# Recurrence of an RWKV layer: hi and lo parts of the values stacked on 64 rows, the bonus on VectorE, context stores from ScalarE's queue

**Profile.** The page is one execution under the profiler, slowest core; times in us unless marked ns, Lnnn a source line. Parts: engine busy times, 40 slices in busy tenths (PEclk is TensorE's granted clock), DMA queues, the critical chain, the costliest instruction groups (busy, mean ns, idle before and its releaser), DMA issues.

```text
span 1859.6 us, 26751 instructions
## 1 busy us (share of the span) xinstructions
PE 1680.1 (90%) x10608; PEld 1297.0 (70%) x10608; DVE 1050.0 (56%) x1788; ACT 716.2 (39%) x1487; POOL 519.3 (28%) x262
## 2 busy tenths in 40 slices
PE   4799999599999999989898877999998779999998
PEld 2678779366666666567787774666655558988998
DVE  3735624577788788756556535777777634322221
ACT  2343442322232233314424325777777623211211
POOL 0513404577877777600000011101000001111111
PEclk7698897699999999989998888999999879999999
DMA  4021222724334333321211214434333340201010
GB/s 161 18 89 38 70 87 75 255 88 138 109 115 140 116 116 107 106 84 52 89 53 36 99 57 127 114 102 118 113 93 92 130 170 1 71 1 71 0 36 18
DMA packets 115042, 165.27 MB, mean 89 GB/s; under 512 B 25072, under 2 KB 95344, under 8 KB 114928
## 3 DMA queue, kind: packets, MB, share of 16 engines
q1 hardware_dynamic: 113120, 162.07, 26.9%
q10 hardware_dynamic: 1808, 1.62, 0.3%
HBM read 106.78 MB, written 56.89 MB: 88 GB/s over the span
## 4 chain that ended last, share of the span: by engine, by line
PE 77%; DVE 9%; DMA 6%; issue 4%; ACT 2%; POOL 2%; SPq 0%; DVEq 0%; ACTq 0%; POOLq 0%
PE ps_all L728 18%; PE ps_all L730 16%; PE ps_all L729 16%; PE ps_all L1052 5%; DMA val_sb<-v_mid 4%; PE ps_all L1041 3%; PE ps_all L1125 3%; PE ps_all L828 2%; PE ps_all L816 2%; PE ps_all L1067 2%; DVE masked_s L1887 2%; PE ps_all L817 1%; PE ps_all L759 1%; DVE ring L1738 1%; DMA res_in<-x_mid 1%
## 5 line engine op out<-in xcount | busy, mean ns | idle before, releaser
L1606 POOL TENSOR_TENSOR ring<-ring,rec_in 128x1600 f32<-128x1600 f32 x64 | 232.6, 3634 | 106.2 <-DVE ring L1738 106.1
L1738 DVE TENSOR_TENSOR_SCAN ring<-rec_in,ps_all 128x400 f32<-128x400 f32 x256 | 238.7, 974 | 8.5
L1887 DVE CUSTOM_DVE_ANT_0 masked_s<-ps_all,mask_r 100x472 f32<-100x472 f32 x256 | 150.9, 646 | 98.0 <-PE ps_all L1041 98.0
L1729 DVE TENSOR_TENSOR ps_all<-rec_in,ps_all 128x792 f32<-128x792 f32 x128 | 124.5, 973 | 113.2 <-ACT ps_all L1273 113.1
L1456 ACT ACTIVATE probs<-masked_s,row_min 100x472 f32<-100x472 f32 x256 | 173.4, 679 | 36.1 <-DVE row_min L1887 35.9
L1641 POOL TENSOR_TENSOR hid_hi<-hid,one 128x400 fp32r<-128x400 f32 x64 | 54.7, 855 | 363.0 <-ACT hid L1525 363.0
L1951 DVE TENSOR_TENSOR hid_lo<-hid,hid_hi 128x400 fp32r<-128x400 f32 x64 | 36.8, 575 | 200.3 <-POOL hid_hi L1641 200.3
L1052 PE MATMUL ps_all<-heads_sb,probs 100*124 100x100 f32 x1024 | 124.4, 262 | 23.2 <-DVE pT L1892 23.0
L1525 ACT ACTIVATE hid<-ps_all,vec 128x400 f32<-128x400 f32 x64 | 38.1, 596 | 258.2 <-PE ps_all L730 258.2
L1052 PEld LDWEIGHTS ps_all<-heads_sb,probs 100*124 100x124 f32 x1024 | 98.8, 143 | 51.8 <-DVE pT L1892 43.5
L1555 POOL TENSOR_TENSOR mixed_raw<-mixed_raw,ext 128x1600 f32<-128x1600 f32 x16 | 68.0, 4280 | 210.1 <-DVE mixed_raw L1692 210.1
(11 more groups left out here) (286 smaller groups left out, 4220.2 us busy)
## 6 DMA issues: line engine op xcount, KB each, us to landing
rec_mid<-rec_out SPq DMA_DIRECT2D x16, 800.0 KB, 3.6
rec_in<-rec_mid SPq DMA_DIRECT2D x16, 800.0 KB, 4.5
v_mid<-v_out SPq DMA_DIRECT2D x48, 248.0 KB
val_sb<-v_mid SPq DMA_DIRECT2D x16, 744.0 KB
k_mid<-k_out SPq DMA_DIRECT2D x64, 182.0 KB, 3.4
key_sb<-k_mid SPq DMA_DIRECT2D x16, 728.0 KB
ctx_raw<-ctxT SPq DMA_DIRECT2D x16, 722.0 KB, 8.2
w_raw<-w_mlp SPq DMA_DIRECT2D x8, 1024.0 KB, 10.2
```

The lines of the kernel that those rows point to most:

```text
L1606: tt(ring[U % RING], ring[U % RING], spread(rec_in[T % CT][:, 2, :], 1, 4), ALU.mult).then_inc(weighed.sem, 1)
L1729: v.tensor_tensor(vals, spread(by_seq(rec_in[ct][:, 0, :])[:, :, 0:LEN - 1], 1, 2), vals, ALU.mult).then_inc(outer_ready.sem, 1)
L1738: last = v.tensor_tensor_scan(ring[U % RING][:, i, :], w, bank[i][:, 0:GT], 0.0, ALU.mult, ALU.add)
L1887: v.tensor_tensor_reduce(masked_s[a][0:LEN, :], bank[a][0:LEN, 0:KEYS], mask_r[s % 2][0:LEN, :], 1.0, MASKED, ALU.add, ALU.min, accum_out= ...
```

**Timings so far.**

| what | value |
|---|---|
| time, median of 3 runs | 1863.73 us (1857.46 to 1867.64) |
| the profiled execution | 1861.4 us, span 1859.6 us |
| busy share of the span | TensorE 90%, VectorE 56%, ScalarE 39%, GpSimd 28% |
| chain that ended last | TensorE 77%, VectorE 9%, DMA 6%, issue 4% |
| DMA from 320 to 345 us, and from 345 to 372 us | 264 and 262 GB/s |
| TensorE's granted clock from 345 to 372 us | 0.50, busy 12.81 us |
| ScalarE's `v_out` copies waiting for an earlier store, 372 to 790 us | 71.8 us in 14 waits |
| TensorE from 790 to 847 us | busy 8.86, 8.50, 7.90 and 9.33 us of 10 each, then 13.25 of 17 |

**Computes.**

```python
w = jnp.exp(-jnp.exp(w)).reshape(B, L, H, S)
r, k, v = ...                      # projections, each (B, L, H, S)
def step(s, inp):
    k_l, v_l, w_l, r_l = inp
    a = k_l[..., :, None] * v_l[..., None, :]
    out = jnp.einsum('bhs,bhst->bht', r_l, faaaa * a + s)
    s_new = a + w_l[..., None] * s
    return (s_new, out)
_, outs = jax.lax.scan(step, s0, (k, v, w, r))
y = group_norm(outs) * g
x = x + y @ Wo.T
xk2, xr2 = mixes of layer_norm(x) and its shift by one token
x = x + sigmoid(xr2 @ fWr.T) * (square(relu(xk2 @ fWk.T)) @ fWv.T)
# cross attention: queries from x, keys and values of context rows and of x
kv = (concatenate([context, x], axis=1) @ kv_w + kv_b)
```

**Modification.** The values of a tile are read a second time from DRAM, so that each group of 32 rows lies twice on 64 rows (`v_dup`). ScalarE rounds them with a sign for each row and cuts out the low rows, and GpSimd adds the two, so that 64 rows hold `hi` and `lo` and one matmul takes the place of two. The bonus is multiplied and added by VectorE instead of by GpSimd and TensorE, and ScalarE's two copies for it go. The context stores are issued by ScalarE, and the values have three buffers instead of two. Memory is laid out anew: the context tiles lie over the weights `w_fv` and `w_q`, and the doubled values over what the projections use. Therefore these weights are loaded behind the last context store, the other channel-mixing weights at tiles 4 to 6, and two sequences' context work, not one, lies in channel mixing. The core of the diff:

```diff
+        w_ctx = [mem.split(n, [P, CT, C]) for n in ("w_ck", "w_cv")]
+        assert mem.word <= w_off_at
+        mem.at(w_fv_at)
+        ctx_s = [mem.split(f"ctx{p}", [P, CT, CTXE]) for p in range(2)]
+        k_out = [sb(f"k_out{m}", [P, CTXE]) for m in range(CT)]
...
             sp.wait_ge(rec_stored.sem, 80 * (GROUPS - 1))
             sp.wait_ge(v_ready.sem, v_ready.at(GROUPS - 1))
-            for ct in range(CT):
+            def load_values(T):
+                g, ct = divmod(T, CT)
+                sp.wait_ge(v_pads_set.sem, v_pads_set.per)
+                if T > 0:
+                    sp.wait_ge(v_lo_set.sem, T)
+                src = rec_mid[1, ct, :, g * GT:(g + 1) * GT - 1].rearrange("(h p r) n -> p r h n", h=HALF, p=2)
+                for p in range(2):
+                    for d in range(2):
+                        row = 64 * p + 32 * d
+                        sp.dma_start(v_dup[row:row + 32, :, 1:GT], src[p]).then_inc(v_in.sem, 16)
+            load_tile(0, 0)
+            load_values(0)
+            for ct in range(1, CT):
                 load_tile(0, ct)
             store_rec(GROUPS - 1)
...
             for m in range(2):
                 sp.dma_start(w_ctx[m][2], rows(w_kv[m])).then_inc(weights_in[5 + m].sem, 16)
-            for s in range(2):
-                load_ctx(s)
-            for n in range(4):
-                sp.dma_start(w_off_s[n][2], rows(w_off[n])).then_inc(weights_in[n].sem, 16)
+            load_ctx(0)
             for T in range(TILES):
+                if T + 1 < TILES:
+                    load_values(T + 1)
+                if T == 0:
+                    load_ctx(1)
+                if 4 <= T < 7:
+                    sp.dma_start(w_off_s[T - 4][2], rows(w_off[T - 4])).then_inc(weights_in[T - 4].sem, 16)
                 if 2 <= T < SEQS:
                     sp.wait_ge(ctx_full.sem, ctx_full.at(T - 2))
                     load_ctx(T)
                 if T > 0:
-                    for m in range(CT):
-                        store_ctx_keys(T - 1, m)
                     store_y(T - 1)
-                    for n in range(3):
-                        store_ctx_values(T - 1, n)
             store_y(TILES - 1)
...
             load_gate(0)
             load_x3(0)
-            for m in range(CT):
-                store_ctx_keys(SEQS - 1, m)
             load_yg(1)
+            load_x3(1)
+            sp.wait_ge(ck_stored.sem, 16 * CT * SEQS)
             for n in range(3):
-                store_ctx_values(SEQS - 1, n)
+                sp.wait_ge(cv_stored[n].sem, 16 * SEQS)
+            sp.dma_start(w_off_s[3][2], rows(w_off[3])).then_inc(weights_in[3].sem, 16)
             sp.dma_start(w_off_s[4][2], rows(w_q)).then_inc(weights_in[4].sem, 16)
-            load_x3(1)
...
-                for i in (2 * h, 2 * h + 1):
-                    rows_i = slice(32 * i, 32 * i + 32)
-                    mm(bank[i][:, 0:GT], pick_r[rows_i, q, :], v_hi2[T % 2][rows_i, :], start=True, stop=False)
-                    last = mm(bank[i][:, 0:GT], pick_r[rows_i, q, :], v_lo2[T % 2][rows_i, :], start=False, stop=True)
+                for j in range(2):
+                    rows_j = slice(64 * j, 64 * j + 64)
+                    last = mm(bank[2 * h + j][:, 0:GT], pick_r[rows_j, q, :], v_pair[T % 2][rows_j, h, :], start=True, stop=True)
                 last.then_inc(vals_full.sem, 1)
...
-                if q == 3:
-                    pe.wait_ge(bonus_ready.sem, T + 1)
-                    for i in range(4):
-                        last = mm(bank[4][32 * i:32 * i + 32, 0:GT], ident[:, 32 * i:32 * i + 32], bonus, start=False, stop=True)
+                    last = mm(bank[4][32 * i:32 * i + 32, 0:GT], window[:, col:col + 32], ring[X % RING][:, i, :], start=q == 0, stop=q == 3)
                 last.then_inc(summed.sem, 1)
             def sum_bonus(T):
                 pe.wait_ge(rk_ready.sem, T + 1)
                 if T > 0:
-                    pe.wait_ge(bonus_out.sem, T)
+                    pe.wait_ge(bonus_ready.sem, T)
                 mm(bank[5][:, 0:GT], f_ones[:, T % CT, :], rk, start=True, stop=True).then_inc(bonus_full.sem, 1)
...
                         spread_values(U, h)
-                        if U >= QUADS:
+                        if QUADS <= U < ALL_UNITS - QUADS:
                             context(U // QUADS - 1, U % QUADS * HALF + h)
...
                 if n is not None:
                     y_project(n)
                     mean_2(n)
                 if g is None:
-                    ctx_values(SEQS - 1, 0, (0, 1, 2, 3))
+                    for i in (1, 2):
+                        ctx_values(SEQS - 2, i, (0, 1, 2, 3))
...
                     var_2(n)
                 if g is None:
-                    for i in (1, 2):
+                    for m in range(CT):
+                        ctx_keys(SEQS - 1, m)
+                    for i in range(3):
                         ctx_values(SEQS - 1, i, (0, 1, 2, 3))
                 if g is not None:
...
-            def keep_y(T):
-                act.wait_ge(summed.sem, QUADS * (T + 1))
-                if T >= 2:
-                    act.wait_ge(y_stored[T % 2].sem, 16 * (T // 2))
-                af(y_out[:, T % 2, :], bank[4][:, 0:GT], ACT.Copy).then_inc(y_ready.sem, 1)
-            def keep_bonus(T):
+            def high_v(T):
+                act.wait_ge(v_in.sem, 16 * 4 * (T + 1))
                 if T > 0:
-                    act.wait_ge(summed.sem, QUADS * T)
-                act.wait_ge(bonus_full.sem, T + 1)
-                af(bonus, bank[5][:, 0:GT], ACT.Copy).then_inc(bonus_out.sem, 1)
-            def high_v(T):
-                act.wait_ge(tile_in[T % CT].sem, 32 * (T // CT) + 32)
-                if T >= 2:
-                    act.wait_ge(vals_full.sem, vals_full.at(QUADS * (T - 1) - 1))
-                af(v_hi2[T % 2][:, 1:GT], rec_in[T % CT][:, 1, 0:GT - 1], ACT.Copy).then_inc(v_hi_set.sem, 1)
+                    act.wait_ge(v_lo_set.sem, T)
+                af(v_hi, v_dup, ACT.Copy, scale=sign).then_inc(v_hi_set.sem, 1)
+                af(v_low, v_dup, ACT.Copy, scale=is_low).then_inc(v_hi_set.sem, 1)
             def split_ctx(s):
...
             def keep_ctx_values(s, n):
-                p, before = n % 2, s if n == 1 else 2 * s + n // 2
-                if before > 0:
-                    act.wait_ge(cv_stored[p].sem, 16 * before)
+                if s > 0:
+                    act.wait_ge(cv_stored[n].sem, 16 * s)
                 act.wait_ge(ctx_full.sem, ctx_full.at(s, CT + n + 1))
                 w = min(KT_W, CTXE - n * KT_W)
-                af(v_out[p][0:w, :], bank[6 + (s * CHUNKS + CT + n) % 2][0:w, :], ACT.Copy).then_inc(ctx_kept.sem, 1)
+                af(v_out[n][0:w, :], bank[6 + (s * CHUNKS + CT + n) % 2][0:w, :], ACT.Copy).then_inc(ctx_kept.sem, 1)
+            def store_ctx(s, i):
+                act.wait_ge(ctx_kept.sem, ctx_kept.at(s, i + 1))
+                if i < CT:
+                    act.dma_start(k_mid[s, :, i, :], k_out[i]).then_inc(ck_stored.sem, 16)
+                else:
+                    act.dma_start(v_mid[s, :, i - CT, :], v_out[i - CT][0:KT_W, :]).then_inc(cv_stored[i - CT].sem, 16)
             def high_ctx_w(m):
...
                     for h in range(HALF):
                         start_states(U, h)
                         slot = q * HALF + h
-                        if T > 0 and slot < CT:
+                        if 0 < T < TILES - 1 and slot < CT:
                             keep_ctx_keys(T - 1, slot)
-                        if T > 0 and slot >= 5:
+                        if 0 < T < TILES - 1 and slot >= 5:
                             keep_ctx_values(T - 1, slot - 5)
+                        if 0 < T < TILES - 1 and slot not in (0, 5):
+                            store_ctx(T - 1, slot - 1 if slot < 5 else slot - 2)
+                        if 1 < T < TILES and slot == 0:
+                            store_ctx(T - 2, CHUNKS - 1)
                     if q == 0 and T + 1 < TILES:
                         high_v(T + 1)
                     if q == 1:
                         split_ctx(T)
-                if q == 2:
-                    if T > 0:
-                        keep_y(T - 1)
-                    if T < TILES:
-                        keep_bonus(T)
...
                         if ct == 0 and g == 0:
-                            await_weights(act, "off", 4)
-                            af(w_off_s[4][0], w_off_s[4][2], ACT.Copy).then_inc(off_hi.sem, 1)
+                            for i in (3, 4):
+                                await_weights(act, "off", i)
+                                af(w_off_s[i][0], w_off_s[i][2], ACT.Copy).then_inc(off_hi.sem, 1)
                         if ct > 0:
                             act.wait_ge(kk_ready.sem, kk_ready.at(g, ct))
...
-                tt(v_lo2[T % 2][:, 1:GT], rec_in[T % CT][:, 1, 0:GT - 1], v_hi2[T % 2][:, 1:GT].bitcast(F32), ALU.subtract).then_inc(v_lo_set.sem, 1)
```

(155 more changed lines are left out.)

**After the run.** Run time went up by 1.6%.

The changed kernel took 1892.38 us (1882.26 to 1900.73) beside 1860.60 us of the kernel before: a ratio of 1.016, 95% interval 1.012 to 1.020. The profiled execution took 1886.4 us, its span is 1884.6 us.

| stage, us | before | after | difference |
|---|---|---|---|
| start to the first store of y | 392.3 | 417.9 | +25.6 |
| first to last store of y | 394.6 | 378.7 | -15.9 |
| last store of y to the memsets ahead of attention | 326.4 | 338.4 | +12.0 |
| attention and MLP | 746.3 | 749.5 | +3.2 |

What follows compares the result with a forecast made beforehand. TensorE was taken to bound a tile of the recurrence, with VectorE nearly a second limit. The terms summed as -34 - 3 + 26 + 11 = 0, giving 1860 us, between 1840 and 1881.

Steps and rivals of the forecast that it cites:

- The late start: Start of the recurrence: loads queued on SyncE behind a memset bring the context weights' low part about 26 us later.
- What a tile gives back: Recurrence: a tile falls from 27.20 to 24.8 us; fourteen tiles give back about 34 us, the last about 3.
- spreading one half: TensorE in a tile: two matmuls take 0.3 us instead of 0.57, saving about 2 us over eight halves.
- The strongest way to a slower kernel: In the tiles: seven store issues hold ScalarE up, VectorE waits, a tile takes 26 us, total 1878 us; slower 0.29.
- The bonus on VectorE: In a tile: two added bonus operations cost VectorE about 1.2 us, bringing it to 23.2 us, nearly a second limit.
- Behind the recurrence: After the recurrence: one sequence's context work, 16 us of TensorE partly in gaps, and a late weight load, together about 11 us.

**Why the prediction was wrong: the loads between the tiles were left out.**

The prediction was 1860 us, no change, from a late start of 26 us, tiles that give back 37, and 11 us behind the recurrence. The changed kernel took 1892.4 us, 1.6% more than before.

**The main cause.** The new order of issue on SyncE's queue costs 34 to 41 us, more than the 31.0 us that the lighter tiles give back where nothing holds them up. At the start the loads of the doubled values wait for the memset that zeroes their first column, at 338.2 us, and tile loads, stores and context weights stand behind them: the first tile of y is stored 25.6 us later than before. With those loads issued behind the stores, and nothing else changed, it was stored 23.4 us earlier again, 3.8 of which lie ahead of the memset and are no doing of the order; that kernel took 1864.8 us. In six tiles of the middle ScalarE waits for transfers, and the tiles lose some 15 us by it; with the three channel-mixing weights loaded at tile 0 instead of one at each of tiles 4, 5 and 6 the recurrence got back 15.1 us and the kernel took 1868.4 us. With both undone it took 1851.9 us, 40.5 less than the changed kernel and 0.994 (0.991 to 0.996) of the kernel before, so the rest of the change is a gain. By stages of the profiles the two are worth 18.8 us from the memset to the first store of y and 15.1 in the tiles.

**The late start: right.** Predicted 26 us for the low part of the context weights, measured 26.5 (364.9 to 391.4 us). The steps were read correctly too: the memset, SyncE's order, and ScalarE waiting for the second tile's values, 26.4 us idle.

**What a tile gives back: the step that failed.** Predicted were 24.8 us for a tile and 37 us in all; from the first to the last store of y the kernel gained 15.9. Two parts are missing. The larger, 15.1 us, is a wait that the prediction put at nothing: the diff put 1 MB loads in front of the context load in the same queue, and I counted only TensorE, VectorE and ScalarE for a tile. In one such tile the context load took 15.65 us to land, 8.2 in the median before. The smaller, about 6 us, is size: with the waits gone the stage gains 31.0 us (394.6 to 363.6), not 37. I took 0.3 us for spreading one half, and it takes 0.38 instead of 0.57, so eight halves save 1.5 us, not 2.1. An undisturbed tile takes 25.1 us, before 27.2, and TensorE is busy in all of it; fourteen times the 0.3 us over the forecast are 4 us, and one late tile of 26.6 us, whose cause stays open, has most of the rest.

**The other engines in the tile.** The strongest way to a slower kernel that was named, ScalarE held up by seven store issues until VectorE starves, with 1878 us, did not come about: in undisturbed tiles TensorE has no idle time, with the stores on ScalarE's queue and 23.3 us of VectorE work in 25.1. The kernel was slower by another way than this one. The bonus on VectorE fits into time that it had free. The Trainium skill, "DMA: Bandwidth & Descriptors", section "Issuing engines are not separate DMA queues", says that transfers issued by different engines run on the same 16 DMA engines and interleave, and that a second issuing engine saves only issue time. The traces do not speak against it: with the stores on the other queue, and the three weights loaded early, the context load landed 9.8 us after its issue in the median, 8.2 before, so it did not become faster; as the value loads now stand in front of it, this is no clean test.

**Behind the recurrence: the right size, in part by luck.** Predicted 11 us, from the context work of one sequence and the late load of a channel-mixing weight; measured 12.0. TensorE's busy time in this stage grew by 9.5 us (282.1 to 291.6). The load itself was in time: it landed 5.4 us after its issue at 865.3 us, and ScalarE rounded the weight only at 878.0. What was late is an order of work: VectorE made this weight's low part behind its work on the next group's `y`, and TensorE waited 7.1 us for it. With that part moved ahead of this work the stage fell by 5.1 us, and the kernel, the two orders of issue undone as well, took 1843.4 us, 0.988 (0.983 to 0.993) of the kernel before.

**What stays open.** That the 1 MB loads at tiles 4 to 6 cause the waits is shown by moving them; whether it is their place in front of the context load or their bytes alone isn't, as no kernel here loads them in the same tiles behind it. While that context load was under way, from 528.5 to 544.6 us, the 16 DMA engines were busy for 0.68 of the time at 226 GB/s; from 343 to 361 us they had been busy for 0.99 at 349 GB/s. The waits go on for three tiles after the last of the three loads, and when the start alone was mended they went on longer (386.7 us from first to last store of y, 378.7 in the changed kernel). That the values then have no slack left and each late tile makes the next late is argued from the waits, not tested. The medians of the two kernels lie 31.8 us apart and their profiles 25.0; the difference isn't placed. Attention and MLP, which no kernel here changes, take 741 to 752 us from profile to profile, so single medians here are less sure than the stages.

**What to carry to other kernels.**

Read the order of every queue that a diff touches as a chain of its own: whatever waits at its head delays all that stands behind it, here 6.6 MB of loads and stores and the weights after them. When a diff moves a load, ask what stands behind it in the queue and which engine waits for that, also where the engine's own work gets lighter. A gain on the busiest engine counts only in tiles whose data is there.

**What the runs showed of the hardware.**

Spreading the values with half the matmuls saved only a third of the time: two on 64 rows each take 0.38 us to the next product, and four on 32 rows each took 0.57. The matmuls of such a pair run side by side: on 64 rows one takes 0.45 us in the median and the two together span 0.45 us, and the first two on 32 rows spanned 0.45 us as well. In the kernel before, the second pair began 0.28 us after the first (606.61 and 606.89 us) and the next product 0.28 us after that (607.17). So the four had cost two short pairs and not four matmuls one behind the other, and the one pair that is left is longer, 0.38 us instead of 0.28. Why a pair on 64 rows takes longer no run here shows.

Issuing seven stores a tile held nothing up: on ScalarE's queue one took 0.33 us for the keys and 0.27 for the values in the median, and in an undisturbed tile of 25.11 us TensorE was busy for 25.11.
